# Row statistics of a gathered graph stage taken one trip earlier, with their buffers doubled

## The diff under test

The statistics and powers get two buffers by the parity of the trip. DVE takes the statistics of trip g+2 in trip g, at the same place in its stream; POOL takes the powers of g+2 there and gathers g+3. Such a gather refills the buffer of trip g+1 and so waits for `xn_done` of trip g+1. ACT takes the squares of g+3, behind the evictions of the second tensor product's transposes (`inputs_t`) and no longer ahead of the copy of MG. ACT's loop ends one round earlier, with six trips unrolled behind it instead of two.

```diff
-        lst = sb("lst", [EP, 2 * T, 3])
-        lrs = sb("lrs", [EP, 2 * T, 2])
+        lst = pair("lst", [EP, 2 * T, 3])
+        lrs = pair("lrs", [EP, 2 * T, 2])
...
-                ahead = 3 if l else 2
-                for g in range(ahead):
-                    gathers(Trip(0, g))
+                gathers(Trip(0, 0))
+                gathers(Trip(0, 1))
                 if l == 0:
                     inv_norms(Trip(0, 0))
+                gathers(Trip(0, 2))
+                if l == 0:
+                    inv_norms(Trip(0, 1))
 
                 def edge_trip(tr):
-                    if l == 0 and tr.has(1, ETRIPS):
-                        inv_norms(tr.shift(1))
-                    if tr.has(ahead, ETRIPS):
-                        gathers(tr.shift(ahead))
+                    if l == 0 and tr.has(2, ETRIPS):
+                        inv_norms(tr.shift(2))
+                    if tr.has(3, ETRIPS):
+                        gathers(tr.shift(3))
                     if tr.has(-1, ETRIPS):
                         scatters(tr.shift(-1))
...
@@ ScalarE @@
                     radial_out(Trip(0, 0))
+                    squares(Trip(0, 2))
...
                     if tr.has(1, ETRIPS):
                         norm_t(tr.shift(1))
                         radial_chunk(tr.shift(1), 2)
-                    if tr.has(2, ETRIPS):
-                        squares(tr.shift(2))
                     if tr.has(1, ETRIPS):
                         messages_out(tr.shift(1))
 
                     ac.wait_ge(S["d_ready"], cnt(ph, "d_ready", tr))
                     ac.activation(pc[:, :, :], dd[:, :, :], ACT.Exp).then_inc(S["exp_done"], 1)
                     inputs_t(tr)
+                    if tr.has(3, ETRIPS):
+                        squares(tr.shift(3))
...
-                trips(ac, ETRIPS, edge_trip, EBUF)
+                trips(ac, ETRIPS, edge_trip, EBUF, 3)
...
@@ VectorE @@
                     norm_stats(Trip(0, 0))
                     norm_rows(Trip(0, 0))
+                    norm_stats(Trip(0, 1))
                     inputs(Trip(0, 0))
 
                     def edge_trip(tr):
-                        if tr.has(1, ETRIPS):
-                            norm_stats(tr.shift(1))
+                        if tr.has(2, ETRIPS):
+                            norm_stats(tr.shift(2))
                         products(tr)
                         if tr.has(1, ETRIPS):
                             norm_rows(tr.shift(1))
```

More of the change, by code:

```diff
@@ L831, in inv_norms @@
                     c = Chain(gp, S, ph, "gp", tr, go)
-                    c.step(gp.tensor_scalar(lrs[:, :, :], lst[:, :, 1:3], 1e-5, None, ALU.add))
-                    gp.tensor_tensor(lrs[:, :, :].rearrange("p a b -> p (a b)"),
-                                     lrs[:, :, :].rearrange("p a b -> p (a b)"),
+                    b = tr.b
+                    c.step(gp.tensor_scalar(lrs[b][:, :, :], lst[b][:, :, 1:3], 1e-5, None, ALU.add))
+                    gp.tensor_tensor(lrs[b][:, :, :].rearrange("p a b -> p (a b)"),
+                                     lrs[b][:, :, :].rearrange("p a b -> p (a b)"),
                                      mhalf[0:EP, 0:4 * T], ALU.pow).then_inc(S["pow_done"], 1)
                     c.end()
-                ahead = 3 if l else 2
-                for g in range(ahead):
-                    gathers(Trip(0, g))
+                gathers(Trip(0, 0))
+                gathers(Trip(0, 1))
                 if l == 0:
                     inv_norms(Trip(0, 0))
+                gathers(Trip(0, 2))
+                if l == 0:
+                    inv_norms(Trip(0, 1))
                 def edge_trip(tr):
-                    if l == 0 and tr.has(1, ETRIPS):
-                        inv_norms(tr.shift(1))
-                    if tr.has(ahead, ETRIPS):
-                        gathers(tr.shift(ahead))
+                    if l == 0 and tr.has(2, ETRIPS):
+                        inv_norms(tr.shift(2))
+                    if tr.has(3, ETRIPS):
+                        gathers(tr.shift(3))
                     if tr.has(-1, ETRIPS):
@@ L1619, in norm_stats @@
                     for i in range(2 * T):
-                        ve.bn_aggr(lst[:, i, 0:2], bst[:, i, :])
+                        ve.bn_aggr(lst[b][:, i, 0:2], bst[:, i, :])
                     ve.wait_ge(S["sq_done"], cnt(ph, "sq_done", tr))
-                    ve.tensor_reduce(lst[:, :, 2], sqv[:, :, :], AX.X, ALU.add).then_inc(S["stat_done"], 1)
+                    ve.tensor_reduce(lst[b][:, :, 2], sqv[:, :, :], AX.X, ALU.add).then_inc(S["stat_done"], 1)
                     ve.wait_ge(S["stat_done"], cnt(ph, "stat_done", tr))
@@ L1631, in norm_rows @@
                         o = XN[:, i % T, 192 + CS * (i // T):192 + CS * (i // T) + CS]
-                        ve.tensor_scalar(o, src[:, i % T, 0:CS], lst[:, i, 0:1], lrs[:, i, 0:1],
+                        ve.tensor_scalar(o, src[:, i % T, 0:CS], lst[b][:, i, 0:1], lrs[b][:, i, 0:1],
                                          ALU.subtract, ALU.mult)
@@ L1637, in norm_rows @@
                         ins = ve.tensor_tensor(o, src,
-                                               bc(lrs[:, side * T:side * T + T, 1:2].unsqueeze(3), (EP, T, 3, CV)),
+                                               bc(lrs[b][:, side * T:side * T + T, 1:2].unsqueeze(3), (EP, T, 3, CV)),
                                                ALU.mult)
```

## The computation

```python
def _equiv_layernorm(s, v, gamma_s, beta_s, gamma_v):
    mu = jnp.mean(s, axis=-1, keepdims=True)
    var = jnp.var(s, axis=-1, keepdims=True)
    s_n = (s - mu) * jax.lax.rsqrt(var + EPS) * gamma_s + beta_s
    rms = jnp.sqrt(jnp.mean(jnp.sum(v * v, axis=-1), axis=-1, keepdims=True) + EPS)
    v_n = v / rms[..., None] * gamma_v[None, :, None]
    return (s_n, v_n)
...
s_n, v_n = _equiv_layernorm(s, v, gamma_s, beta_s, gamma_v)
msg_s = (s_n @ Ws_src)[src] + (s_n @ Ws_dst)[dst]
msg_v = einsum('ncx,cd->ndx', v_n, Wv_src)[src] + einsum('ncx,cd->ndx', v_n, Wv_dst)[dst]
w1 = rbf @ W_rbf
m1_s, m1_v = _cg_tp(msg_s, msg_v, y0, y1, ...w1...)       # EE, products, O
a = sum(leaky(m1_s @ W_alpha) * alpha_dot)                # LK, al
...                                                       # softmax over the edges of a node
m2_s, m2_v = _cg_tp(val_s, val_v, y0, y1, ...)            # E2, O2
agg = segment_sum(alpha * h, dst)
```

## Where the time went without the edit

| | |
|---|---|
| time, median of three | 5514.55 us |
| profiled execution | 5522.92 us, span 5521.1 us |
| busy: PE, DVE, POOL, ACT | 4053.4, 3976.0, 3464.6, 2290.0 us |
| E0 (about 300 to 1500 us), per 300 us: DVE, PE, POOL | 255 to 256, 242 to 251, 209 to 210 us |

### Its profile

One profiled execution on the slowest core, in us unless ns is written; L12 is line 12 of the kernel. 1 busy time (PEld: TensorE's weight loads), 2 busy tenths in 40 slices (PEclk: granted clock), 3 DMA queues, 4 the chain that ended last, 5 costly groups with the idle time before them and its releaser, 6 DMA issues.

```text
span 5521.1 us, 96619 instructions
## 1 busy us (share of the span) xinstructions
PE 4053.4 (73%) x19471; PEld 3044.4 (55%) x19471; DVE 3976.0 (72%) x14143; ACT 2290.0 (41%) x4753; POOL 3464.6 (63%) x4409
## 2 busy tenths in 40 slices
PE   0888888888856658777666667777566699997887
PEld 0666666666645554454455544444466555555665
DVE  0788888888869984554588865555688766665998
ACT  0333333333325553333244443333355544443777
POOL 2576667666734447888544458888565677885444
PEclk9877777777768878888766668888767699998999
DMA  8111111111118872222366642222577522223776
GB/s 296 33 36 34 34 36 37 34 35 36 37 49 228 234 210 54 53 53 53 87 180 179 179 126 55 55 54 55 142 209 214 168 59 61 61 63 104 235 235 205
DMA packets 750652, 594.36 MB, mean 108 GB/s; under 512 B 307647, under 2 KB 643023, under 8 KB 748448
## 3 DMA queue, kind: packets, MB, share of 16 engines
q1 hardware_dynamic: 574850, 410.69, 26.5%
q0 software_dynamic: 157568, 143.55, 11.1%
q10 hardware_dynamic: 18078, 38.60, 1.8%
HBM read 361.87 MB, written 245.17 MB: 110 GB/s over the span
## 4 chain that ended last, share of the span: by engine, by line
DVE 31%; issue 23%; POOL 15%; PE 14%; DMA 9%; ACT 3%; SPq 3%; DVEq 1%; POOLq 1%; ACTq 0%
POOL agg L823 6%; DVE nbs L1916 5%; DMA agg<-OUT,scid 3%; PE ps L1165 3%; DVE AGN L1863 3%; POOL G L793 3%; DVE R L1892 3%; POOL Y L793 3%; PE ps L1288 2%; DVE nmv L1923 2%; PE ps L1355 2%; DMA es_in<-in_edge_attr 2%; SPq L674 2%; PE ps L1254 2%; DVE R L1904 2%
## 5 line engine op out<-in xcount | busy, mean ns | idle before, releaser
L823 POOL DMA_INDIRECT agg<-OUT,scid x800 | 1018.2, 1273 | 326.9 <-issue 251.6
L1573 DVE TENSOR_TENSOR PR<-ps,WT 128x500 f32<-128x500 f32 (+1 forms) x500 | 329.9, 676 | 709.3 <-PE ps L1355 687.8
L1412 PE MATMUL ps<-nwm,WT 128*128 128x128 f32 (+1 forms) x3136 | 593.6, 347 | 186.6 <-DVE R L1892 185.7
L1412 PEld LDWEIGHTS ps<-nwm,WT 128*128 128x128 f32 x3136 | 527.0, 244 | 278.1 <-DVE R L1892 235.1
L793 POOL DMA_INDIRECT G<-tab_a,gidx x400 | 520.9, 1302 | 136.4 <-issue 126.6
L1288 PE MATMUL ps<-rb,PR 128*125 128x193 f32 (+2 forms) x1600 | 542.0, 427 | 4.0 <-DVE PR L1573 2.3
L793 POOL DMA_INDIRECT Y<-in_x,gidx x300 | 414.2, 1381 | 87.8 <-issue 87.5
L877 POOL TENSOR_TENSOR nrs<-nrs,mhalf 128x4 f32<-128x4 f32 x392 | 411.1, 1049 | 71.8 <-POOL nrs L876 71.8
L1916 DVE BATCH_NORM_STATS2 nbs<-R 128x6 f32<-128x160 f32 x1568 | 394.0, 314 | 13.5
L1165 PE MATMUL ps<-ident,es_in 125*16 125x125 f32 (+2 forms) x800 | 164.2, 345 | 317.3 <-DMA es_in<-in_edge_attr 311.9
L1165 PE MATMUL ps<-ident,X 128*128 128x128 f32 x1176 | 246.1, 348 | 195.2 <-ACT XR L1112 188.5
(11 more groups left out here) (255 smaller groups left out, 10336.8 us busy)
## 6 DMA issues: line engine op xcount, KB each, us to landing
X<-tab_a SPq DMA_DIRECT2D x196, 322.0 KB, 3.8
AG<-agg SPq DMA_DIRECT2D x98, 384.0 KB, 3.1
agg<-AG ACTq DMA_DIRECT2D x16, 2304.0 KB, 45.6
tab_a<-Y SPq DMA_DIRECT2D x100, 322.0 KB, 4.3
AG<-agg SPq DMA_DIRECT2D x98, 328.0 KB, 4.5
AG<-agg SPq DMA_DIRECT2D x98, 324.0 KB, 3.7
AG<-agg SPq DMA_DIRECT2D x98, 322.0 KB, 3.7
X<-tab_b SPq DMA_DIRECT2D x98, 322.0 KB, 4.1
```

The costliest lines, as they stand in the source:

```text
L823: gp.indirect_dma_start(agg[:, :], bass.IndirectOffsetOnAxis(ap=scid[b][:, j:j + 1], axis=0), OUT[b][:, j, :], None, bounds_check=AROWS - ...
L1412: pe.matmul(NPO[b][:, j // 2, o + 32:o + w], NT[b][:, j * NP:(j + 1) * NP], nwm[l][:, :], start=l < 3, stop=True, skip_group_check=l == 3)
```

## Measured

The kernel needs nearly the same time, 0.28% less.

The changed kernel takes 5506.06 us (median of ten runs, 5497.31 to 5512.95), the kernel before 5520.54 us on the same chips (5513.8 to 5534.98). The ratio is 0.9972, 95% interval 0.9964 to 0.9981: 0.28% less, 14.5 us by the medians. The profiled execution of the changed kernel spans 5495.9 us.

A forecast was written before the change was run, and what follows sets the result against it. A ring of DVE, PE and ACT was taken to bound each first-edge-stage trip; 6 us (trips DVE sets) and 13 us (MG) gave 19 us less, partly eaten by slower start and one more unrolled piece: 5497 us, range 5462 to 5516.

The forecast's parts named there:

- The copy of MG: First edge stage: MG is copied ahead of its need, so DVE's 0.27 us wait goes; 49 x 0.27 = 13 us.
- The wait for the powers is mostly off the ring: At XN, first edge stage: the 1.57 us wait a trip goes, but mostly comes back as a longer wait at LK.
- Six microseconds from the trips that VectorE sets: First edge stage, trips without a wait at LK: 0.5 us saved in each, 12 trips, 6 us.
- GpSimd absorbs the later gathers: On POOL, first edge stage: 4.16 us idle before its powers absorbs gathers starting some 1.5 us later.
- The other side that the forecast named: ACT's queue: gathers land after it reaches the squares, evictions held back 0.8 us a trip, near 5550 us; slower: 0.10.

## Looking back

### Why the prediction was right in its outcome and wrong in three of its terms

**The main cause.** The kernel is 0.28% faster because ScalarE takes the squares of the gathered rows behind the evictions of the second product, and no longer stands for a gather ahead of the copy of MG that VectorE needs. That move alone, in the kernel before, gives 5493.63 us against 5517.28 us, ratio 0.9954. The rest of the change, the statistics and powers a trip ahead with the later gathers, gives about 10 us of that back, by intervals that touch (0.9942 to 0.9967 and 0.9964 to 0.9981). The ring below is the round from VectorE over TensorE and ScalarE back to VectorE that sets the time of a trip. In what follows, EE to LK is the way of a trip from the end of the tensor product's inputs to VectorE's first instruction on the logits, LK to EE the way from there to the next inputs, and both are summed over forty trips. In the changed kernel the first is 9.7 us shorter than before and the second 5.2 us.

**The copy of MG: right mechanism, term too small.** The forecast took 0.27 us a trip, 13 us in all, from the wait for MG alone. The wait went (10.7 us in forty trips), but the move alone measured 24 us. LK to EE fell by 16.7 us and EE to LK by 8.5 us in those trips. The part over the 10.7 us shows in the traces and was not tried by itself. In LK to EE it is 6 us of short VectorE instructions that were drawn out less (the copy EE<-MG fell from 362 to 286 ns). In EE to LK it goes with TensorE's clock, which alternates between 2.4 and 1.2 GHz (1 and 0.5 in the records) and is given here as a mean: the fourth trip of a round took 16.0 us at a granted clock of 0.81 or 0.82 in ten rounds of ten before, and with the move in two of ten, and the granted clock from 300 to 1500 us rose from 0.77 to 0.82. What the clock does to this leg shows in two trips of the changed kernel with the same 77 matmuls (the stretch from the end of EE to LK; the third number from the end is the granted clock):

```profile
808.84:823.49 14.65, 14.60 (x77) 11.93 (x78) 12.26 (x46) 4.49 (x9) 9.49 (x7) 0.89 0.13 28
867.19:883.36 16.17, 16.11 (x77) 13.39 (x78) 12.46 (x47) 4.06 (x7) 10.45 (x8) 0.81 0.14 30
```

PE is busy in nearly all of both, and the second is 1.5 us longer: length times clock is about 13 us in both. In 240 trips of eight kernels, those in which VectorE does not stand for instructions, this product lies between 13.1 and 13.5 us, so TensorE sets the leg there. Why the clock is granted in another pattern after the move is not shown.

**The wait for the powers is mostly off the ring: right for three trips of four.** The forecast took most of the 1.57 us a trip to come back as a wait for O. All 65.9 us of it went, and DVE stood 12.1 us longer before LK and 22.9 us longer before the attention. With both costs of the change largely taken out (two instructions of DVE in other forms, the loop moved by 24 instructions) the kernel has a ratio of 0.9951, against 0.9954 for the squares moved alone, in which the 1.57 us wait stands in every trip. So the early powers brought no time in the end. That they are worth nothing by themselves is not shown: beside the squares moved alone this kernel has 9.8 us less in EE to LK, and loses 8.8 us again in LK to EE, where the scaling in its new form takes 425 ns against 297 and EE<-MG 520 against 286.

**Six microseconds from the trips that VectorE sets: right place, sized too small, and cancelled by a cost that the forecast didn't have.** The forecast gave 0.5 us to each trip in which VectorE does not wait for the evicted O before the logits; it is the first trip of each round of the loop. EE to LK took 16.77 us in those trips before and after. The 1.57 us at XN went, and a second stand of about 1.5 us inside the row statistics came, 35.3 us in 20 times instead of 20.0 in 10. It comes from the 22 instructions that the change puts ahead of DVE's loop: as many semaphore increments put there in the kernel before brought the same stand, and that kernel took 5539.93 us against 5517.28 us. With 24 increments there in the changed kernel the stand goes, and these trips take 15.37 us: the early powers are worth 1.4 us in each of them, nearly three times the 0.5 of the forecast. But that kernel took 5525.53 us, ratio 1.0012, as 18 of thirty other trips then ran at a clock of 0.81 or 0.82 instead of 5, and 87 short instructions were drawn out instead of 63. The Trainium skill, in "Runtime: NRT & Kernel Launch", section "Instruction fetch mechanics", says that instructions are fetched in sequence and that a taken branch to a place outside the window held forces a fetch before execution goes on. The trace agrees for the first stand of a round, which begins at the loop's branch: VectorE stands from 837.0 to 838.91 us, and an instruction packet begins at 837.0 us. The second stand falls behind the fifth of eight statistics that follow one another without a branch; the next packet begins at 839.4 us, and the statistics that stood from 839.64 us go on at 841.27 us.

**GpSimd absorbs the later gathers: this step failed.** The forecast saw 4.16 us of idle time on GpSimd ahead of the powers and took gathers that start 1.5 us later to be free. They start 3.0 us later: on average 5.8 us ahead of the logits, where it was 8.8. GpSimd did absorb that. But an engine that is early enough can still hinder another: its issues of gathers and scatters now meet short copies and scalings of VectorE between LK and EE. With the squares moved and the gathers merely held until XN is written, the kernel took 5519.9 us against 5523.69 us, 0.41% more than with the squares moved alone; the copy of yc rose from 165 to 490 ns and the scaling of MG from 297 to 505 ns, and LK to EE grew by 16.5 us in forty trips. 80 of the short instructions there were drawn out in the stage instead of 32, and 63 in the changed kernel. With those two instructions in forms of two tensor operands, the changed kernel's ratio fell from 0.9972 to 0.9953. The Trainium skill, in "SBUF — State Buffer", section "Who interferes with whom", says that a copy or tensor_scalar of VectorE can run in a mode that takes a port pair which it shares with GpSimd, that one then blocks for the other, and that `tensor_tensor` has no such mode. The trace agrees in that the copy took about 0.61 us when it began 0.61 to 0.64 us into an issue, and the same bytes as a maximum of two tensors took 160 ns on average. In one point it differs: copies that began up to 0.57 us into an issue kept their own duration, so by the measurement the whole issue doesn't block.

**The sum.** 19 us were counted, for a forecast of 5497 us, and 14.5 us measured by the medians, for 5506.06 us. They are near each other by luck, because a gain twice the size was met by a cost that wasn't counted, not because the terms held. The other side that the forecast named, squares late in ScalarE's queue, did not come: the waits of the stage have no line any more in which the squares wait for a gather.

What stays open is the clock. Of the later gathers' cost, the stretched instructions account for LK to EE: from 300 to 1500 us the copy of yc and the scaling of MG took 21.4 us more and the copy E<-MG 5.5 us less. EE to LK grew by 7.3 us as well, and 9 of thirty trips ran at a clock of 0.82 or less instead of 4. Whether the later issues bring that about through VectorE's lateness, or something else does, no run separates.

### What to carry to other kernels

Split a change that moves several things, and time each part: here the move of the squares alone is worth 24 us and the larger part around it costs about 10. An engine with idle time isn't free to be shifted: look at which short instructions of the busy engine its new place falls on. When one instruction stands for no semaphore at the head of a loop, put a few empty instructions ahead of the loop to see whether the place of the code is the cause, and expect the trips that follow to change too: here the clock they were granted and the GpSimd issues that they met.

### What the runs showed of the hardware

- In the first edge stage of the eight kernels, all 403 copies of yc and MG and scalings MG<-SG that began 0.58 to 1.10 us after the start of an indirect DMA's issue on POOL were drawn out, to an end 1.19 to 1.60 us after it (0.57 to 0.62 us for 0.17; 0.50 to 0.70 for 0.29; 0.51 to 0.73 for 0.28). Of the 34 that began between 1.10 and 1.20 us ten were, of the 625 that began earlier none, and of the 738 that began over 1.20 us after it four were, by 0.07 to 0.08 us. The smaller scaling SG<-SG was drawn out in 7 of its 68 starts between 0.58 and 1.10 us.
- 22 semaphore increments executed once, ahead of a loop, made the whole kernel 0.41% slower (ratio 1.0041), through an instruction fetch that then falls into every round: DVE stands a second time, for 2.0 to 2.2 us, and an instruction packet begins within 0.45 us of each stand's start.
- Taking a 1.5 us stand out of every fourth trip made the kernel slower, 1.0012 instead of 0.9972, with 87 short instructions drawn out instead of 63 and 18 trips of thirty at the low clock instead of 5; two short instructions in other forms turned that into 0.9951.
- TensorE's granted clock alternated between full and half speed (2.4 and 1.2 GHz), and the stretch from EE to LK took 14.5 to 15.1 us where its mean was 0.87 or more and 15.8 to 16.2 us where it was 0.82 or less. The eight kernels, which do not differ in TensorE's work, had 3 to 18 such slow trips in thirty.
